# Attention on one core: value matmuls in groups of four key tiles every second step, against two in every step

**Profile.** How to read it: one execution, slowest core, us unless ns; L and a number is a source line. 1 busy time by engine, 2 the same in 40 slices (tenths; PEclk the granted TensorE clock), 3 DMA queues, 4 the chain that set the end, 5 groups by cost and what they waited for, 6 DMA issues and landing times. The chain is left out here.

```text
span 3021.7 us, 49011 instructions
## 1 busy us (share of the span) xinstructions
PE 2942.0 (97%) x16896; PEld 2203.2 (73%) x16896; DVE 1886.3 (62%) x2891; ACT 1288.3 (43%) x2251; POOL 270.3 (9%) x517
## 2 busy tenths in 40 slices
PE   6999999999999999999999999999997999999999
PEld 5766866776677667767766776677666888888887
DVE  5677377647755774677377647755776555655555
ACT  2554255335524551554155335524553233333323
POOL 0011011101110110011011101110110000000000
PEclk9999999999999999999999999999998999999999
DMA  5542554274336435642554274336434322222332
GB/s 188 172 98 78 189 144 94 80 218 109 76 106 209 98 70 164 172 97 78 185 146 95 78 218 110 77 106 210 99 69 143 94 72 77 75 78 73 94 94 69
DMA packets 268256, 355.26 MB, mean 118 GB/s; under 512 B 157728, under 2 KB 158496, under 8 KB 268064
## 3 DMA queue, kind: packets, MB, share of 16 engines
q1 hardware_dynamic: 251680, 319.24, 36.6%
q0 software_dynamic: 16384, 33.59, 4.9%
HBM read 195.44 MB, written 117.44 MB: 104 GB/s over the span
## 5 line engine op out<-in xcount | busy, mean ns | idle before, releaser
L434 DVE TENSOR_REDUCE neg_max<-ps 128x1 f32<-128x1024 f32 x512 | 624.1, 1219 | 68.6 <-PE ps L581 68.6
L280 ACT ACTIVATE pr<-ps,neg_max 128x1024 f32<-128x1024 f32 x512 | 569.3, 1112 | 22.2 <-DVE neg_max L434 22.2
L292 ACT ACTIVATE pt<-ps 128x512 f32<-128x512 f32 x512 | 306.5, 599 | 626.6 <-PE ps L588 626.6
L588 PEld LDWEIGHTS ps<-ident,pr 128*128 128x128 f32 x4096 | 445.8, 141 | 156.4 <-issue 95.4
L588 PE MATMUL ps<-ident,pr 128*128 128x128 f32 x4096 | 552.1, 278 | 7.9 <-ACT pr L280 7.9
L601 PE MATMUL ps<-pt,v_sb 128*64 128x256 f32 x4096 | 549.7, 391 | 0.0
L473 DVE COPY pt<-ps 128x512 f32<-128x512 f32 x512 | 352.9, 689 | 280.8 <-PE ps L588 280.8
L581 PE MATMUL ps<-k_hh,q_st 128*128 128x512 f32 x1024 | 446.3, 436 | 0.0
L601 PEld LDWEIGHTS ps<-pt,v_sb 128*64 128x64 f32 x4096 | 250.4, 136 | 254.0 <-issue 176.4
L581 PE MATMUL ps<-k_ll,q_st 128*128 128x512 f32 x1024 | 401.7, 392 | 0.0
L260 POOL DMA_DIRECT2D ho_hi<-o_stage x256 | 132.7, 518 | 1986.2 <-DVE o_stage L455 1840.0
(11 more groups left out here) (110 smaller groups left out, 3805.2 us busy)
## 6 DMA issues: line engine op xcount, KB each, us to landing
k_hh<-k_hi_scratch SPq DMA_DIRECT2D x128, 256.0 KB, 4.9
k_ll<-k_lo_scratch SPq DMA_DIRECT2D x128, 256.0 KB, 5.8
xb<-x SPq DMA_DIRECT2D x36, 512.0 KB, 8.4
x_res<-x_scratch SPq DMA_DIRECT2D x66, 256.0 KB, 3.2
v_scratch<-v_stage SPq DMA_DIRECT2D x64, 256.0 KB, 2.8
q_hi_scratch<-qk_stage_hi SPq DMA_DIRECT2D x64, 256.0 KB, 2.1
q_lo_scratch<-qk_stage_lo SPq DMA_DIRECT2D x64, 256.0 KB, 2.4
v_sb<-v_scratch SPq DMA_DIRECT2D x64, 256.0 KB, 2.9
```

The costliest lines, as they stand in the source:

```text
L280: nc.scalar.activation(pr[:, t % 2, :], ps[:, S_BANK + 2 * (t % 2):S_BANK + 2 * (t % 2) + 2, :].rearrange("p a n -> p (a n)"), ACT.Exp, bi ...
L292: nc.scalar.activation(pt[:, (i // UNIT) % 2, 0:4, (i % UNIT) * P:(i % UNIT + 1) * P], ps[:, T_BANK, :].rearrange("p (k q) -> p k q", k=4) ...
L434: nc.vector.tensor_reduce(neg_max[:, t % 4:t % 4 + 1], ps[:, S_BANK + 2 * (t % 2):S_BANK + 2 * (t % 2) + 2, :].rearrange("p a n -> p (a n) ...
L588: last = nc.tensor.transpose(ps[:, T_BANK + j, k * P:(k + 1) * P], pr[:, t % 2, (4 * j + k) * P:(4 * j + k + 1) * P], ident[:])
```

**Old kernel.**

| | before |
|---|---|
| time, median of 3 | 3026.34 us |
| span of the profiled execution, this is also its own time | 3021.7 us |
| TensorE matmuls busy | 2942.0 us (97%) |
| VectorE busy | 1886.3 us (62%) |
| ScalarE busy | 1288.3 us (43%) |
| mean granted TensorE clock | 0.996 |
| value matmuls, L601: records, busy, mean of one | 4096, 549.7 us, 391 ns |
| transposes, L588: records, busy, mean of one | 4096, 552.1 us, 278 ns |
| scores, L581: records, busy | 2048, 848.0 us |
| row maxima, L434: mean of one | 1219 ns |
| exponentials, L280: mean of one | 1112 ns |

**Task.**

```python
# x: (8, 512, 32, 32); layer 0, N = 1024, head_dim = 64
h = group_norm(x, gn_scale, gn_bias)
qkv = jnp.einsum('oc,bcn->bon', qkv_w, h.reshape(B, C, N)) + qkv_b[None, :, None]
q, k, v = (t.reshape(B, 8, 64, N) for t in jnp.split(qkv, 3, axis=1))
attn = jax.nn.softmax(jnp.einsum('bhcn,bhcm->bhnm', q * scale, k), axis=-1)
out = jnp.einsum('bhnm,bhcm->bhcn', attn, v).reshape(B, C, N)
x = x + (jnp.einsum('oc,bcn->bon', proj_w, out) + proj_b[None, :, None]).reshape(x.shape)
# layer 1: one head over the same positions, then res * gamma + x
```

**Change tried.** The value matmuls of a unit are no longer spread over all four steps. Steps with odd i run four key tiles (eight matmuls of the program), those with even i none. The waits that stood ahead of the first group move with it from i % 4 == 0 to i % 4 == 1. Scores, transposes, the sums, and the programs of all other engines stay as they are.

```diff
-                        if not (first and i < UNIT):
+                        if not (first and i < UNIT) and i % 2 == 1:
                             k = i // UNIT - 1
-                            if i % UNIT == 0:
-                                pe.wait_ge(t_act, s0 + i)
+                            if i % UNIT == 1:
+                                pe.wait_ge(t_act, s0 + i - 1)
                                 pe.wait_ge(v_loaded[(k // 2) % 2], head_loads(s0, k // 2) * 16)
                                 if not (first and k < 2):
                                     pe.wait_ge(o_done, u0 + k - 1 if first else back + k + 1)
-                            values(k % 2, (k // 2) % 2, range(2 * (i % UNIT), 2 * (i % UNIT) + 2))
+                            values(k % 2, (k // 2) % 2, range(4 * ((i % UNIT) // 2), 4 * ((i % UNIT) // 2) + 4))
                             if i % UNIT == UNIT - 1:
                                 pe.wait_ge(rep_done, u0 + k + 1)
                                 sums_across(k % 2)
```

**Predicted.** TensorE sets the pace in the first layer's attention, but even steps would wait on ScalarE's chain; 120 units x 0.85 = 102 us, second layer unchanged, so 3026 + 102 = 3128 us, range 3100 to 3150.

**Effect.** Change in run time: +3.6%.

| | before | after |
|---|---|---|
| time, median of four | 3025.54 us | 3135.38 us (3131.65 to 3138.36) |
| ratio to before | | 1.0364, 95% interval 1.035 to 1.0377 |
| span of the profiled execution | 3021.7 us | 3136.2 us |
| TensorE matmuls busy | 2942.0 us (97%) | 2924.0 us (93%) |
| start of layer 1's first projection after all weights and inputs (L1026 of the kernel before, L1024 of the changed one) | 2306.2 us | 2421.2 us |

What follows compares the result with a forecast made beforehand.

Steps and rivals of the forecast that it cites:

- The main cause: First layer's attention: even steps without values wait for ScalarE's exponential; a pair of steps takes 6.24 us against 5.94.
- The size of the floor: First layer's even step: transposes come 2.44 us apart, not 1.95, as traced in each batch element's first unit.
- The odd step: First layer's odd step: eight more value matmul records add 0.83 us, making the step 3.80 us.
- The step behind a unit's end: Once per four-step unit, the even step following ScalarE's copy of the reciprocals waits longer, by an estimated 0.25 us.
- The sum: First layer's attention: a unit loses 2 x 0.30 + 0.25 = 0.85 us, and 120 units lose 102 us.
- VectorE keeps up: First layer's steps: VectorE, with about 2.6 us of work in a step, keeps up with 3.1 us.
- The way to the other side: Even steps don't wait for the exponential: 1.95 us each, pair 5.75, 240 pairs save 0.19 each, 2980 us; faster: chance 0.04.

**Why the prediction was right.**

What it said, step by step, against what was measured (3135 us, predicted 3128):

- **The main cause: an even step without values waits for the exponential.** It said that the floor of a step is a chain through ScalarE, half the transposes, the copy out of PSUM, the exponential behind it, the next transposes, and that two tiles of values had hidden it. This is the cause of the measured loss, and it is shown. TensorE's waits for the exponential rose from 7.9 to 138.8 us. With the exponential on half its columns (0.69 us in place of 1.12) the gap between changed and unchanged kernel fell from 110 to 13 us, while the unchanged kernel gained 5. With the exponential put ahead of the copy in one step of four the changed kernel fell from 3135 to 3051 us, and that step's wait alone vanished. One more ScalarE instruction, which takes 0.10 us of the chain, added 24.5 us, close to 256 times 0.10.
- **The size of the floor.** It took 2.44 us from the steps without values at the head of a batch element, and the changed kernel has 2.44 in each even step that doesn't follow a copy of reciprocals (128 of 240). That a steady step would behave like a rare one of the same make-up was the useful guess. By the Trainium skill, PSUM — Partial Sum Buffer, section on engine and sequencer instructions, ScalarE's queue is strict first in, first out. The trace agrees: at each even step the maximum was long there, since VectorE had finished it during the values (in one unit's rows at 410.82 + 1.23 = 412.05 us, for an exponential that began at 414.26), and the exponential still began only behind the copies.
- **The odd step.** 3.80 us predicted, 3.83 measured: eight value records and eight more were put at 1.02 + 0.83 = 1.85 us, and are 1.88 (from 417.47 to 419.35 us in the changed kernel's timeline). Two separate groups of eight take 2.03 to 2.04. So the group of sixteen saves some 0.15 us in each pair of steps, not 0.2. The Trainium skill, TensorEngine Tiling (Array Packing), Key Properties, says that changing the tiling mode drains TensorE; the values run on half the columns of the array, scores and transposes on all. The rows agree in kind: the weight loads of a group of values, and those of the transposes behind it, each begin after 0.36 to 0.39 us without a load. Whether the drain is all of the 0.15 us wasn't tried.
- **The step behind a unit's end.** Once in a unit the even step follows ScalarE's copy of the reciprocals, and the prediction estimated 0.25 us for that, in all 15 units of a batch element. The even step there is 2.66 us, 0.22 over 2.44, and it occurs 14 times in a batch element: the unit without values at its head has no reciprocals to copy. The unit's first pair of steps is 2.66 + 3.83 = 6.49 us against 5.89 before, 0.60 more where 0.30 + 0.25 = 0.55 was forecast.
- **The sum.** It took 0.85 us a unit and 120 units, 102 us. 112 units show 0.93 (12.10 to 13.03 us) and 8 show 0.67, together 110 us, and that is the measured loss. Of the 8 us missing, 0.05 us of the first pair and 0.03 of the second (2.44 + 4.10 against 2.96 + 3.24, some 0.33 where 0.30 was forecast) make 9 in the 112 units; the 8 units without the copy give 1 back.
- **VectorE keeps up.** The prediction said that VectorE isn't what the even steps wait for. It isn't: the exponential waited 22.5 us for row maxima, against 22.2 before, and with ScalarE's exponential halved and VectorE's work left whole, 102 us came back. The 2.6 us of work a step that it put down for VectorE was too much for the mean. In the kernel before VectorE was busy 76% of the time from 420 to 560 us (106.69 of 140), 2.3 us of a step of 3.02.
- **The way to the other side.** It was priced at 2980 us, if the exponential ended no wait: then what the group of sixteen saves would be a gain. The runs don't reach that state in the whole kernel, since even with half the exponential a wait of 0.26 us stays behind each unit's end. In the other half of a unit they come close: there the changed kernel takes 6.12 us for a pair of steps, and the kernel before, with the same half exponential, 6.21. That the whole kernel would win is argued, not shown.

The busy share is the row that could have misled. TensorE was 97% busy before, which invites the thought that only the number and kind of its instructions count; yet the change left them all in place, made it busy 18 us less, and cost 110 us.

**What to carry to other kernels.**

Work that fills a pipelined step is also what hides the chain of another engine through that step. Before filler work is grouped into every second step, take the shortest step the chain allows, from a place in the trace where the filler is missing already: here 2.44 us against 2.97 with two tiles, so at most 0.53 us of each step's values could be moved away. A split of 1 and 3 tiles stayed above that floor in the ordinary even step; it lost 22 us, most of them behind the unit's end, where the floor is 2.66 us.

An order on an engine that serves two consumers has to be judged by both. Putting the exponential ahead of the copy won back 84.5 us where the values started a step later, and cost 26 us in the kernel before, where in ten units of fifteen the values, which need the copy, then started later.

**What wasn't expected of the hardware.**

ScalarE instructions that follow each other overlap: an 8-column copy has a duration of 0.20 us in the rows, but adds 0.10 us to the chain it stands in, in each of the 256 waits. The sum of durations overstates what a small instruction costs there. The Trainium skill, ScalarE: Activation LUTs, section on what ACT_TABLE_LOAD costs, gives an overlap of about 93 ns for back-to-back activations; the trace agrees, with 0.10 us.
